# A fused two-layer vision block on one Trainium2 core: the scan stored by pairs of directions, a mixer worked three images deep, a transform stage driven by a list of steps, gates for two images at once

## The chip, the cores and the metric

The kernel runs on one core of a Trainium2 chip, in one launch. The core has five engines that take their instructions from queues of their own: PE (TensorE, matmuls and transposes, with PEld for its weight loads), DVE (VectorE), ACT (ScalarE), POOL (GpSimd) and SP (SyncE, which here only issues DMAs). Engines wait for one another through semaphores that the program counts by hand. The metric is the device time of one execution in microseconds (us), smaller is better; the median of several runs is quoted, and next to it one execution that the hardware profiler recorded.

## What is computed

Input: x of 4 images x 256 channels x 32 x 32 (L = 1024 positions an image). All is fp32.

```python
# layer 0: a Mamba-like mixer over four directions, Di = 512, N = 16, R = 16
xin, z = split(layernorm(x) @ w_in);  xc = silu(conv3x3(xin) + b_conv)
xs   = [rows, columns, rows reversed, columns reversed] of xc     # 4 directions
dt, Bs, Cs = split(einsum(xs, w_xproj));  dt = softplus(w_dt @ dt + b_dt)
h    = exp(dt * A) * h + (dt * x) * B                             # scan over L
ys   = sum_n h * C  (+ Ds * xs)
y    = ys[0] + turn(ys[1]) + flip(ys[2]) + turn(flip(ys[3]))      # one sum, row order
x    = x + (resid + (layernorm(y) * silu(z)) @ w_out)
# layer 0, second half: softly mixed experts; the expert weights come from
w    = softmax(mean(layernorm(x), images) @ Wr + br)
x    = x + sum_e w[:, e] * expert_e(layernorm(x))
# layer 1: 2-D DCT of layernorm(x) over the 32 x 32 positions, added to x
x    = x + dct_h(dct_w(layernorm(x)))
# layer 1, second half: softmax over 8 experts, the best 2 kept, gated sum
x    = x + sum_top2 gate * expert(layernorm(x))
```

## The kernel before

The program is a row of stages that follow one another in time; a stage begins when the one before it has ended on all engines: front, **scan**, **mix**, soft (the mixed experts), **dct**, dispatch, moe, **combine**. The order on each engine is written out by hand, as one function per engine and stage. The change touches the four stages in bold.

**Scan** (`scan_stage`). An image is 16 groups: 4 directions (stored in the order rows, rows reversed, columns, columns reversed, so the first two share one reading order and the last two the other) times 4 channel blocks of 128. A group is 16 units, one for each state n; a unit is one DVE scan over 128 x 1024 (L926). Six of the states make their product with B on POOL (L878) and with C on DVE (L934); the other ten make the first on PE (L679) and the second on POOL (L885). PE sums the 16 products of a group into one PSUM tile (L699, `yps`), and in the next group this tile is drained into `yacc`, which holds one image in SBUF: by ACT for the four groups of the first direction (L813, a copy), by DVE for the other twelve (L947, an addition). After the second direction SP stores `yacc` to `turn_d` and loads it back with rows and columns exchanged (in group 8 of each image, at n = 6 and n = 10; `s_out`, `s_back`); after the fourth it stores the sum to `ysum_d`. Once per direction, in the third group of the direction before, PE makes the next `xdbl` (L640, 48 rows for dt, B and C); SP writes its B and C rows to `rows_d`, from which each unit's rows are fetched by DMA, broadcast over the partitions. SP's queue is in order: what it waits for holds up the fetches behind it.

**Mix** (`mix_stage`). For each image: load y, layernorm over channels (DVE L1156, L1160, normalised by DVE L1168), transpose (PE L1053), affine (ACT L1114), product with silu(z) (POOL L1147), projection with w_out plus xu (PE L1065 and L1067, 8 blocks of 128 positions into a PSUM tile of 8), copy out (ACT L1120), token layernorm (DVE L1176 to L1189), transpose back (PE L1077), copy (DVE L1196). The average over images is summed on DVE into `fs`, and the logits are made from it at the end. SP loads the next y when the transposes of the image before last are done, the next sz when the product is done, the next xu when the projection is done.

**Dct** (`dct_stage`). For each image: layernorm (DVE L1720, ACT L1662), the transform along w (PE L1611), copied out by ACT (L1670), stored and loaded back with rows and columns exchanged (SP L1593, L1598), the transform along h (PE L1620), the sum with x (DVE L1746), layernorm (ACT L1675), transposes and router logits (PE L1630, L1638), and the gate (exp on ACT L1689, some 14 DVE operations, L1756 to L1786). PE takes in turn w(i), route(i-2), h(i-1), and each of the three has a PSUM buffer of its own.

**Combine** (`combine_stage`). 64 gathers on POOL (L2225), two for each of 32 blocks of 128 tokens; each block has a semaphore that ACT and DVE wait for (32 for the two).

## Time and profile before

| | us |
|---|---|
| runs: median (lowest to highest, n = 3) | 5050.8 (5046.79 to 5052.74) |
| the profiled execution: its own time / its span | 5064.14 / 5062.3 |
| scan, from the start of its groups to its last drain | 3020.4 |
| mix | 183.1 |
| dct | 166.2 |
| combine | 92.3 |
| busy over the span: PE / PEld / DVE / ACT / POOL | 83% / 72% / 74% / 54% / 61% |
| mean granted TensorE clock | 0.927 |

Read it thus: the profiled execution is 13.3 us longer than the median of the runs, and 1.8 us of it lie outside its span. The rest of the span belongs to stages that the change leaves alone. The shares of busy time are averages over eight stages, so each stage is read by itself below.

### The profile page before, as it was taken

The numbers are of one execution on the slowest core, as the hardware profiler recorded it, in microseconds if no ns is written. First come the engines' busy times: TensorE is split into PE (matmuls) and PEld (weight loads), VectorE is DVE, ScalarE is ACT, GpSimd is POOL, SyncE is SP. The second block draws the span as 40 slices with busy tenths as digits, with TensorE's granted clock in tenths as the row PEclk, the third lists the DMA queues.
The fourth block names the chain that finished last, engine by engine and source line by source line (L and its number), as shares of the span: only waits on it lengthen the run. The fifth ranks groups of instructions, "written<-read, shape, count | busy, mean of one in ns | idle before, by whom it ended". The sixth has DMA issues, their size and how long they took to land. (4 is left out here: it accounts for less than half of the span.)

```text
span 5062.3 us, 75857 instructions
## 1 busy us (share of the span) xinstructions
PE 4190.1 (83%) x28528; PEld 3641.4 (72%) x28528; DVE 3729.0 (74%) x3404; ACT 2741.9 (54%) x4272; POOL 3085.0 (61%) x1487
## 2 busy tenths in 40 slices
PE   8778888888888888888888888676999963399995
PEld 4367777777777777777777777665888853399994
DVE  5679989999989999999999989763333333266663
ACT  5567556566556557556556646323444432265562
POOL 0079989989988999889899889630000001533335
PEclk9999999999989999999999999887999975699996
DMA  2456676566576666666666666533000031455553
GB/s 109 186 202 217 200 242 219 198 228 225 203 227 224 208 218 224 219 216 218 227 208 221 234 199 209 178 144 134 9 5 8 9 80 47 149 193 182 182 191 106
DMA packets 260391, 872.73 MB, mean 172 GB/s; under 512 B 28090, under 2 KB 65986, under 8 KB 251074
## 3 DMA queue, kind: packets, MB, share of 16 engines
q1 hardware_dynamic: 242418, 764.46, 44.6%
q0 software_dynamic: 17664, 104.12, 5.7%
q8 instruction: 198, 3.24, 0.3%
q14 instruction: 111, 0.91, 0.1%
HBM read 778.29 MB, written 90.18 MB: 172 GB/s over the span
## 5 line engine op out<-in xcount | busy, mean ns | idle before, releaser
L885 POOL TENSOR_TENSOR sc_hc<-sc_hst,sc_crow 128x1024 f32<-128x1024 f32 x640 | 1508.2, 2364 | 301.0 <-DVE sc_hst L926 272.0
L926 DVE TENSOR_TENSOR_SCAN sc_hst<-sc_da,sc_ring 128x1024 f32<-128x1024 f32 x640 | 1446.3, 2276 | 164.3 <-PE sc_ring L679 65.7
L679 PE MATMUL sc_ring<-sc_table,sc_ut 128*128 128x128 f32 x10240 | 1331.0, 286 | 95.8 <-DVE sc_hc L934 41.0
L679 PEld LDWEIGHTS sc_ring<-sc_table,sc_ut 128*128 128x128 f32 x10240 | 1263.7, 201 | 146.7 <-issue 114.9
L699 PE MATMUL sc_yps<-sc_ident,sc_hc 128*128 128x128 f32 x8192 | 1068.3, 281 | 304.7 <-POOL sc_hc L885 304.7
L699 PEld LDWEIGHTS sc_yps<-sc_ident,sc_hc 128*128 128x128 f32 x8192 | 938.5, 144 | 409.4 <-POOL sc_hc L885 359.9
L878 POOL TENSOR_TENSOR sc_dbx<-sc_dtx,sc_brow 128x1024 f32<-128x1024 f32 x384 | 909.9, 2370 | 0.1
L806 ACT ACTIVATE sc_da<-sc_dt,sc_nega 128x1024 f32<-128x1024 f32 x640 | 726.4, 1142 | 304.2 <-DVE sc_hst L926 301.8
L926 DVE TENSOR_TENSOR_SCAN sc_ring<-sc_ring,sc_dbx 128x1024 f32<-128x1024 f32 x384 | 874.0, 2276 | 8.6 <-POOL sc_dbx L878 6.8
L806 ACT ACTIVATE sc_ring<-sc_dt,sc_nega 128x1024 f32<-128x1024 f32 x384 | 427.6, 1114 | 701.8 <-DVE sc_hst L926 428.3
L934 DVE TENSOR_TENSOR sc_hc<-sc_ring,sc_crow 128x1024 f32<-128x1024 f32 x384 | 470.2, 1224 | 53.9 <-DMA sc_crow<-scratch_rows 28.2
L761 ACT ACTIVATE sc_table<-sc_ident,sc_bt 128x128 f32<-128x128 f32 x1280 | 410.7, 388 | 0.0
L1709 POOL MEMSET dc_eps<- 128x1 f32 x1 | 0.1, 98 | 635.4 <-POOLq L1255 635.4
L2075 PE MATMUL mo_up<-mo_xt,mo_w13s 128*128 128x256 f32 (+1 forms) x2880 | 351.9, 283 | 12.5 <-DVE mo_xt L2150 12.5
L2075 PEld LDWEIGHTS mo_up<-mo_xt,mo_w13s 128*128 128x128 f32 (+1 forms) x2880 | 340.7, 177 | 18.2 <-DVE mo_w13s L2145 12.9
L2040 POOL TENSOR_TENSOR mo_w2s<-mo_w,mo_w2s 128x1536 fp32r<-128x1536 f32 x40 | 139.4, 3484 | 305.5 <-ACT mo_w2s L2107 305.5
L864 POOL TENSOR_TENSOR sc_dt<-sc_dt,sc_dtx 128x1024 f32<-128x1024 f32 x64 | 151.8, 2371 | 259.0 <-ACT sc_dtx L785 259.0
L2168 DVE TENSOR_TENSOR mo_hidf<-mo_act,mo_up 128x256 f32<-128x256 f32 x240 | 100.8, 420 | 226.6 <-ACT mo_act L2124 209.3
L1413 ACT ACTIVATE so_h1f<-so_ap,so_bnt,so_bns 128x512 f32<-128x512 f32 x128 | 99.7, 779 | 273.3 <-PE so_ap L1323 263.3
L1492 DVE SCALAR_TENSOR_TENSOR keep_residual<-so_yp,keep_router,keep_residual 128x256 f32<-128x256 f32 (+1 forms) x256 | 111.4, 479 | 170.2 <-PE so_yp L1346 170.2
L1472 DVE TENSOR_TENSOR so_h<-so_h1f,so_h 128x512 fp32r<-128x512 f32 x128 | 88.6, 692 | 198.9 <-ACT so_h L1413 198.9
L1346 PE MATMUL so_yp<-so_wo,so_h 128*128 128x256 f32 x1024 | 231.2, 379 | 0.0
(217 smaller groups left out, 5069.7 us busy)
## 6 DMA issues: line engine op xcount, KB each, us to landing
sc_crow<-scratch_rows SPq DMA_DIRECT2D x1024, 512.0 KB, 4.7
sc_brow<-scratch_rows SPq DMA_DIRECT2D x96, 512.0 KB, 5.9
sc_src<-scratch_xc SPq DMA_DIRECT2D x64, 512.0 KB, 5.5
scratch_sorted<-so_zero SPq DMA_DIRECT2D x40, 256.0 KB, 3.5
mo_xr<-scratch_sorted SPq DMA_DIRECT2D x40, 256.0 KB, 8.5
scratch_y<-mo_yo SPq DMA_DIRECT2D x40, 256.0 KB, 8.4
scratch_sz<-fr_sz SPq DMA_DIRECT2D x4, 2048.0 KB, 6.5
scratch_xc<-fr_xco SPq DMA_DIRECT2D x4, 2048.0 KB, 7.5
```

The costliest lines, as they stand in the source:

```text
L679: mm = pe.matmul(out[:, t * P:(t + 1) * P], ut[:, g % 2, t, :], table[:, r, t, :], start=True, stop=True)
L699: mm = pe.matmul(yps[:, t, :], hc[:, U % HCS, t * P:(t + 1) * P], ident[:], start=(n == 0 and k != 0 and t % 4 == 0), stop=(n == NST - 1), ...
L761: op = act.activation(table[:, r, t, :], ident[:], ACT.Identity, scale=bt[:, kq % 2, t, n:n + 1])
L806: act.activation(out, dt[:, g % 2, :], ACT.Exp, scale=nega[:, k, c, n:n + 1]).then_inc(s_da, 1)
L864: pool.tensor_tensor(d, d, x, ALU.add).then_inc(s_dt, 1)
L878: pool.tensor_tensor(dbx[:, r % DBXS, :], dtx[:, g % 2, :], brow[:, v, :], ALU.mult).then_inc(s_db, 1)
L885: pool.tensor_tensor(hc[:, U % HCS, :], hst[:, grank(U) % HS, :], crow[:, U % CRING, :], ALU.mult).then_inc(s_hg, 1)
L926: dve.tensor_tensor_scan(ordered(out), ordered(decay), ordered(inputs), 0.0, ALU.mult, ALU.add).then_inc(s_h, 1)
L934: dve.tensor_tensor(hc[:, U % HCS, :], tile("x", U), crow[:, U % CRING, :], ALU.mult).then_inc(s_hv, 1)
L1346: mm = pe.matmul(yp[:, t, :], h2[:, e % 2, k, t * P:(t + 1) * P], wo[:, e, k, :], start=(k == 0), stop=(k == CB - 1))
L2040: pool.tensor_tensor(w2s[k][:, 1, :], w2[k][:], w2s[k][:, 0, :], ALU.subtract).then_inc(s_w2lo, 1)
L2075: mm = pe.matmul(up[0:SIZE[q], q % BANKS, which, :], w13s[k2][:, a, col:col + SIZE[q]], xt[:, k2, b, c, :], start=(c == 0 and n == 0), sto ...
```

## The change

- **Scan by pairs.** `xdbl` is made for two directions at once (112 rows, the second direction from row 64), every eighth group in place of every fourth. A *pair* is two directions that share a reading order. Its first direction is drained by ACT, its second by DVE. Each pair is stored by itself in `ysum_d[2, B, L, DI]`: the first plainly with one DMA, the second with rows and columns exchanged with four. `turn_d`, and its loading back, are gone.
- **Mix.** y comes in two parts (`y`, `yc`), each loaded in two halves; DVE adds them block by block (L1209 after), with the statistics behind each addition. The normalising of y and of the tokens, and the copies of the transposed tokens, move from DVE to ACT; the product with silu(z) moves from POOL to DVE (L1238 after). `ya` is a ring of 4 half blocks, `outp` a ring of 3 pairs of blocks, `yg` double. Transposes of image i+1 stand ahead of the projection of image i. The logits are summed over the images in PSUM.
- **Dct.** One PSUM ring of three tiles serves all kinds; PE follows the list STEPS; `gw` and `xw` hold all four images; the copy after the first transform moves from ACT to DVE; the gate is made for two images at once (128 x 1024 elements an operation), all gates at the end.
- **Combine.** One semaphore for two token blocks.

The diff, cut to what the steps below speak of:

```diff
+    ROWS = MEMBER + 2 * NST + R
+    PAIR = 2 * DB
...
         def drained(eng, g):
-            b, gs = g // IMG, g % IMG
-            if gs < DB:
-                eng.wait_ge(s_dra, DB * b + gs + 1)
-            else:
-                eng.wait_ge(s_drd, (IMG - DB) * b + gs - DB + 1)
+            eng.wait_ge(s_drd if g % PAIR >= DB else s_dra, DB * (g // PAIR) + g % DB + 1)
+        def stored(eng, pq):
+            eng.wait_ge(s_yst, 16 * (5 * (pq // 2) + pq % 2))
...
-                if n == 6 and gs == 0 and b > 0:
+                if n == 6 and g > 0 and g % PAIR == 0:
                     drained(sp, g - 1)
-                    store(b - 1)
-                if n == 6 and gs == 2 * DB:
-                    drained(sp, g - 1)
-                    sp.dma_start(turn_d.rearrange("(t p) d -> p t d", p=P), yacc[:]).then_inc(s_out, 16)
-                if n == 10 and gs == 2 * DB:
-                    sp.wait_ge(s_out, 16 * (b + 1))
-                    for w in range(4):
-                        sp.dma_start(yacc[w * W:(w + 1) * W], columns(turn_d, w)).then_inc(s_back, 16)
+                    store(g // PAIR - 1)
                 if U >= CRING:
                     wait_hc(sp, U - CRING)
...
+            def store(pq):
+                rows = ysum_d[pq % 2, pq // 2]
+                if pq % 2 == 0:
+                    sp.dma_start(rows.rearrange("(t p) d -> p t d", p=P), yacc[:]).then_inc(s_yst, 16)
+                else:
+                    for w in range(4):
+                        sp.dma_start(columns(rows, w), yacc[w * W:(w + 1) * W]).then_inc(s_yst, 16)
...
-                    if g % DB == 2 and g + 2 < NG:
+                    if g % PAIR == PAIR - 2 and g + 2 < NG:
+                                xproj(g // PAIR + 1, h, range(part * DB // 2, (part + 1) * DB // 2))
...
-                if n == 1 and g > 0 and (g - 1) % IMG < DB:
+                if n == 1 and g > 0 and (g - 1) % PAIR < DB:
...
-                if n == 1 and g > 0 and (g - 1) % IMG >= DB:
+                if n == 1 and g > 0 and (g - 1) % PAIR >= DB:
...
+                for h in range(2):
+                    if i >= 2 and h == 0:
+                        sp.wait_ge(s_yt, VT * (i - 1))
+                    sp.dma_start(y[:, i % 2, h * HB:(h + 1) * HB], half(ysum_d[0, i], h)).then_inc(s_y[i % 2][h], 16)
+                    if i > 0:
+                        sp.wait_ge(s_ys, TB * (i - 1) + HB * (h + 1))
+                    sp.dma_start(yc[:, h * HB:(h + 1) * HB], half(ysum_d[1, i], h)).then_inc(s_yc[h], 16)
...
+            for i in range(B):
+                sp.wait_ge(s_yg, VT * (i + 1))
                 if i + 1 < B:
-                    sp.wait_ge(s_yt, VT * i)
-                    y_in(i + 1)
-                sp.wait_ge(s_yg, VT * i)
-                sp.dma_start(sz[:], sz_d[i]).then_inc(s_sz, 16)
-                sp.wait_ge(s_out, TB * i)
-                sp.dma_start(xu[:], xu_d[i]).then_inc(s_xu, 16)
+                    sp.dma_start(sz[:], sz_d[i + 1]).then_inc(s_sz, 16)
+                if i + 2 < B:
+                    y_in(i + 2)
+                sp.wait_ge(s_out, TB * (i + 1))
+                if i + 1 < B:
+                    sp.dma_start(xu[:], xu_d[i + 1]).then_inc(s_xu, 16)
...
+            turns(0)
             pe.wait_ge(s_w, 16 * 4)
             for i in range(B):
-                turns(i)
+                if i + 1 < B:
+                    turns(i + 1)
                 if i > 0:
                     turn_back(i - 1)
                 project(i)
+                if i > 0:
+                    logits(i - 1)
...
+            def normalise(i):
+                act.wait_ge(s_nma, i + 1)
+                for t in range(TB):
+                    act.activation(y[:, i % 2, t, :], y[:, i % 2, t, :], ACT.Identity, scale=rs[:, 0, t:t + 1],
+                                   bias=nm[:, 0, t:t + 1]).then_inc(s_yn, 1)
+                    if n >= YA:
+                        act.wait_ge(s_yg, n - YA + 1)
...
-                    pool.tensor_tensor(part(yg, v), part(ya, v), part(sz, v), ALU.mult).then_inc(s_yg, 1)
...
+                    dve.tensor_tensor(y[:, i % 2, t, :], y[:, i % 2, t, :], yc[:, t, :], ALU.add).then_inc(s_ys, 1)
+                    if t > 0:
+                        stat(i, t - 1)
...
+            def gate(i):
+                dve.wait_ge(s_sz, 16 * i + 16)
+                if i >= 2:
+                    dve.wait_ge(s_out, TB * (i - 1))
+                for v in range(VT):
+                    n = VT * i + v
+                    dve.wait_ge(s_yb, n + 1)
+                    dve.tensor_tensor(part(yg[:, i % 2], v), ya[:, n % YA, :], part(sz, v), ALU.mult).then_inc(s_yg, 1)
...
-            normalise(0)
+            gate_scales(0)
+            stats(1)
+            gate(0)
+            gate_scales(1)
             for i in range(B):
+                if i + 2 < B:
+                    stats(i + 2)
                 if i + 1 < B:
+                    gate(i + 1)
+                if i + 2 < B:
+                    gate_scales(i + 2)
                 token_stats(i)
+                token_scales(i)
...
+    STEPS = (("w", 0), ("w", 1), ("w", 2), ("h", 0), ("w", 3), ("h", 1), ("r", 0), ("h", 2), ("r", 1), ("h", 3),
+             ("r", 2), ("r", 3))
+    TILES3 = 3
...
+        freed = {"w": s_g, "h": s_x3, "r": s_tn}
+        order = [(k, i, h) for k, i in STEPS for h in range(2)]
+        def tile(k, i, h):
+            return ring[:, order.index((k, i, h)) % TILES3, :]
+        def wait_tile(eng, k, i, h):
+            at = order.index((k, i, h)) - TILES3
+            if at >= 0:
+                k0, i0, h0 = order[at]
+                eng.wait_ge(freed[k0], 2 * i0 + h0 + 1)
...
+            def out_w(i):
+                if i >= 2:
+                    dve.wait_ge(s_gst, 16 * (i - 1))
+                for h in range(2):
+                    dve.wait_ge(s_wp, 2 * i + h + 1)
+                    dve.tensor_copy(g[:, i % 2, h * HB:(h + 1) * HB, :], rows("w", i, h)).then_inc(s_g, 1)
...
+            for i in range(B):
+                stats(i, 0)
+                scales(i, 0)
+                if i > 0:
+                    out_w(i - 1)
+            residual(0)
+            out_w(B - 1)
+            for i in range(1, B):
+                residual(i)
+            for k in range(B // 2):
+                softmax_numerator(k)
+                gate(k)
...
-                act.wait_ge(s_y[t], 32)
+                act.wait_ge(s_y[t // 2], 32 * TOP)
```

How the change moves instructions, at three places. First SP's queue in mix, before: the names are `mx_y` (the scan's sum), `mx_sz` (silu of z), `mx_xu` (the residual input); what an instruction waits for stands in brackets.

```order
L1033 DMA mx_xu<-scratch_xu 128x2048
L1027 DMA mx_y<-scratch_ysum 128x8x512
L1027 DMA mx_y<-scratch_ysum 128x8x512 [waits mx_gate_turned]
L1040 DMA mx_sz<-scratch_sz 128x4096 [waits mx_gated]
L1042 DMA mx_xu<-scratch_xu 128x2048 [waits mx_projected]
L1027 DMA mx_y<-scratch_ysum 128x8x512 [waits mx_gate_turned]
```

The same queue now, from the load of the first image's xu on:

```order
L1046 DMA mx_xu<-scratch_xu 128x2048
L1050 DMA mx_sz<-scratch_sz 128x4096 [waits mx_gated]
L1036 DMA mx_y<-scratch_ysum 128x4x512 [waits mx_gate_turned]
L1039 DMA mx_yc<-scratch_ysum 128x4x512 [waits mx_gate_sum]
L1036 DMA mx_y<-scratch_ysum 128x4x512
L1039 DMA mx_yc<-scratch_ysum 128x4x512 [waits mx_gate_sum]
L1055 DMA mx_xu<-scratch_xu 128x2048 [waits mx_projected]
L1050 DMA mx_sz<-scratch_sz 128x4096 [waits mx_gated]
```

The load of y for the image after next stood ahead of that of sz and waited for the transposes of an image; now it stands behind the load of sz, which waits for the whole product of an image, and it has two parts.

Second, DVE in mix now, from the end of the second image's statistics to the start of the third's (`mx_yg` is the product with silu(z), `mx_ya` what ACT's affine step makes):

```order
L1215 BN_AGGR mx_mv<-mx_bst 128x2 x7
L1238 TENSOR_TENSOR mx_yg<-mx_ya,mx_sz 128x512 [waits mx_gate_affine,mx_sz_in]
L1238 TENSOR_TENSOR mx_yg<-mx_ya,mx_sz 128x512 [waits mx_gate_affine] x7
L1226 RECIPROCAL mx_rs<-mx_sd 128x8 [waits mx_gate_normed,mx_gate_dev]
L1228 SCALAR_TENSOR_TENSOR mx_nm<-mx_mv,mx_rs 128x8 [waits mx_gate_rdev]
L1209 TENSOR_TENSOR mx_y<-mx_y,mx_yc 128x512 [waits mx_y_columns_in0,mx_y_in00,mx_gate_dev]
```

Before, the product was on POOL, and DVE's order held no instruction that waits for the affine step; now the first image's product stands between the statistics of the second image and of the third, and the second image's product behind those of the third.

Third, PE in dct (`dc_wps`, `dc_hps`, `dc_tnp` are the PSUM tiles of the three kinds), before:

```order
L1611 MATMUL dc_wps<-dc_v,dc_dctw 128x256 x16
L1620 MATMUL dc_hps<-dc_gw,dc_dcth 128x256 x8
L1611 MATMUL dc_wps<-dc_v,dc_dctw 128x256 x8
L1630 MATMUL dc_tnp<-keep_identity,keep_tokens 128x128 x16
L1638 MATMUL dc_lgp<-dc_rw,dc_tnb 128x8 x16
L1620 MATMUL dc_hps<-dc_gw,dc_dcth 128x256 x8
L1611 MATMUL dc_wps<-dc_v,dc_dctw 128x256 x8
```

and now:

```order
L1675 MATMUL dc_ring<-dc_v,dc_dctw 128x256 x24
L1683 MATMUL dc_ring<-dc_gw,dc_dcth 128x256 x8
L1675 MATMUL dc_ring<-dc_v,dc_dctw 128x256 x8
L1683 MATMUL dc_ring<-dc_gw,dc_dcth 128x256 x8
L1692 MATMUL dc_ring<-keep_identity,keep_tokens 128x128 x16
L1699 MATMUL dc_lgp<-dc_rw,dc_tnb 128x8 x16
L1683 MATMUL dc_ring<-dc_gw,dc_dcth 128x256 x8
L1692 MATMUL dc_ring<-keep_identity,keep_tokens 128x128 x16
```

Three transforms along w are issued first in place of two, and the fourth stands ahead of the first image's transposes and logits, where it stood behind them and behind the second transform along h.

## Rows read from the trace of the kernel before

**Rows 1.** Stretches scan, mix, dct: length; each engine's busy us; clock, DMA share, GB/s.

```profile
245.00:3265.40 3020.40, 2580.50 (x19840) 2317.64 (x19840) 2786.59 (x1462) 1845.88 (x2689) 2688.18 (x1152) 0.96 0.64 215
3279.80:3462.90 183.10, 124.31 (x568) 105.65 (x568) 102.26 (x225) 39.17 (x60) 41.01 (x34) 0.77 0.32 118
4099.60:4265.80 166.20, 85.18 (x320) 66.22 (x320) 60.67 (x212) 58.25 (x105) 0.13 (x2) 0.64 0.33 77
```

**Rows 2.** Same view: eight groups of the scan, drain to drain.

```profile
653.02:705.31 52.29, 40.29 (x308) 37.53 (x307) 43.82 (x25) 31.76 (x53) 41.69 (x18) 0.90 0.85 266
705.31:752.04 46.73, 38.44 (x297) 35.80 (x297) 44.09 (x24) 22.60 (x21) 42.22 (x19) 0.93 0.57 192
752.04:798.63 46.59, 45.05 (x332) 36.44 (x331) 43.81 (x24) 23.68 (x24) 41.63 (x18) 1.00 0.60 194
798.63:843.86 45.23, 35.58 (x297) 32.94 (x296) 43.70 (x24) 35.93 (x69) 41.97 (x19) 1.00 0.72 245
1775.73:1823.07 47.34, 39.99 (x321) 37.24 (x320) 42.74 (x24) 31.95 (x56) 41.10 (x19) 0.96 0.76 254
1823.07:1867.52 44.45, 37.06 (x312) 34.56 (x311) 43.01 (x23) 23.60 (x23) 42.58 (x19) 1.00 0.57 202
1867.52:1914.63 47.11, 46.20 (x344) 37.80 (x343) 42.25 (x23) 24.49 (x25) 41.41 (x19) 1.00 0.57 194
1914.63:1959.79 45.16, 38.24 (x324) 35.81 (x322) 42.47 (x23) 36.21 (x68) 41.96 (x19) 1.00 0.74 243
```

**Rows 3.** Groups by line, whole run: busy us, mean ns; idle before, releasers.

```profile
L640 PE MATMUL sc_ring<-sc_src,sc_wx 128*48 128x512 f32 x256 | 123.5, 607 | 25.5 <-DMA sc_src<-scratch_xc 25.5
...
L947 DVE TENSOR_TENSOR sc_yacc<-sc_yps,sc_yacc 128x1024 f32<-128x1024 f32 x48 | 57.5, 1199 | 1.2 <-PE sc_yps L699 1.2
...
L813 ACT ACTIVATE sc_yacc<-sc_yps 128x1024 f32<-128x1024 f32 x16 | 16.2, 1012 | 4.7 <-PE sc_yps L699 4.6
```

**Rows 4.** DVE timeline, two waits: start, length, in brackets the idle time.

```profile
582.32 2.29 DVE L926 TENSOR_TENSOR_SCAN sc_hst<-sc_da,sc_ring 128x1024 f32<-128x1024 f32 x1 [2.24 <-issue]
...
686.33 1.23 DVE L934 TENSOR_TENSOR sc_hc<-sc_ring,sc_crow 128x1024 f32<-128x1024 f32 x1 [7.54 <-DMA sc_crow<-scratch_rows]
```

**Rows 5.** Last line of the view of tile mx_y: its loads.

```profile
DMA to landing us min/median/max: 8.9/9.2/20.0
```

**Rows 6.** Timeline of mix, the same columns.

```profile
3283.43 24.86 SPq L1027 DMA_DIRECT2D mx_y<-scratch_ysum  x2
3290.90 4.84 DVE L1156 BATCH_NORM_STATS2 mx_bst<-mx_y 128x6 f32<-128x512 f32 x8 [25.51 <-DMA mx_br<-br_in]
...
3305.68 3.04 ACT L1114 ACTIVATE mx_ya<-mx_tps,mx_ong 128x512 f32<-128x512 f32 x4 [0.42 <-PE mx_tps L1053]
...
3307.73 1.89 PE L1065 MATMUL mx_outp<-mx_wout,mx_yg 128*128 128x256 f32 x8
...
3309.46 0.59 PE L1067 MATMUL mx_outp<-mx_xu,keep_identity 128*128 128x256 f32 x2
...
3344.08 3.30 PE L1065 MATMUL mx_outp<-mx_wout,mx_yg 128*128 128x256 f32 x8
```

**Rows 7.** Windows within mix, at a slow and a fast stretch of PE.

```profile
3343.80:3347.30 3.50, 3.50 (x12) 2.92 (x11) 3.30 (x8) 0.00 (x0) 0.00 (x0) 0.55 0.74 318
3347.30:3363.00 15.70, 15.70 (x76) 13.79 (x75) 3.86 (x10) 1.84 (x4) 0.00 (x0) 1.00 0.00 1
```

**Rows 8.** Timeline of dct.

```profile
4130.90 2.76 PE L1620 MATMUL dc_hps<-dc_gw,dc_dcth 128*128 128x256 f32 x8 [2.29 <-DMA dc_gw<-scratch_g]
...
4144.35 4.04 ACT L1675 ACTIVATE keep_tokens<-keep_residual,dc_nm,dc_rs 128x256 f32<-128x256 f32 x8 [0.47 <-DVE dc_nm L1738]
...
4252.18 6.99 PE L1638 MATMUL dc_lgp<-dc_rw,dc_tnb 128*128 128x8 f32 x32 [0.69 <-ACT dc_tnb L1684]
...
4260.76 0.69 DVE L1767 TENSOR_TENSOR dc_tie<-dc_pr 128x512 f32<-128x512 f32 x1
...
4265.09 0.22 DVE L1786 TENSOR_TENSOR keep_gates<-dc_pr,dc_sm 128x64 f32<-128x64 f32 x1
```

More of the change, by code:

```diff
@@ L727, in _ @@
                                 part = n - XP_AT[h]
-                                xproj(g // DB + 1, h, range(part * DB // 2, (part + 1) * DB // 2))
+                                xproj(g // PAIR + 1, h, range(part * DB // 2, (part + 1) * DB // 2))
+                    if g % DB == 2 and g + 2 < NG:
                         if n == BT_AT:
@@ L1077, in turn_back, with logits @@
                         mm = pe.transpose(tbp[:, u % 2, t * P:(t + 1) * P],
-                                          tnt[:, h * (TB // 2) + t, c * P:(c + 1) * P], ident[:])
+                                          tnt[:, h * HB + t, c * P:(c + 1) * P], ident[:])
                     mm.then_inc(s_tb, 1)
+            def logits(i):
+                pe.wait_ge(s_tn, 2 * CB * (i + 1))
+                for t in range(TB):
+                    for c in range(CB):
+                        mm = pe.matmul(lgp[:, t, :], tn[:, c, i * L + t * P:i * L + (t + 1) * P], wr[:, c, :],
+                                       start=(i == 0 and t == 0 and c == 0), stop=False, skip_group_check=True)
+                return mm
@@ L1086, in _ @@
                 project(i)
+                if i > 0:
+                    logits(i - 1)
             turn_back(B - 1)
             pe.wait_ge(s_cst, 2)
-            pe.wait_ge(s_fs, 4)
             for t in range(TB):
-                for c in range(CB):
-                    pe.matmul(lgp(t), fs[:, c, t * P:(t + 1) * P], wr[:, c, :],
-                              start=(c == 0), stop=False)
-                mm = pe.matmul(lgp(t), ones[0:1, :], br[:], start=False, stop=True)
-            mm.then_inc(s_lg, 1)
+                pe.matmul(lgp[:, t, :], ones[0:1, :], br[:], start=False, stop=False, skip_group_check=True)
+            logits(B - 1).then_inc(s_lg, 1)
             pe.wait_ge(s_sm, 5)
@@ L1121, in residual, with token_norm @@
+            def token_norm(i):
                 act.wait_ge(s_mw, i + 1)
                 act.activation(sd[:, 1, :], mv[:, 1, :, 1], ACT.Sqrt, bias=eps[:]).then_inc(s_sdb, 1)
+                act.wait_ge(s_nmb, i + 1)
+                if i > 0:
+                    act.wait_ge(s_tb, 2 * CB * i)
+                for t in range(TB):
+                    act.activation(tnt[:, t, :], x1[:, i * TB + t, :], ACT.Identity, scale=rs[:, 1, t:t + 1],
+                                   bias=nm[:, 1, t:t + 1]).then_inc(s_tnt, 1)
@@ L1124, in _, with turned @@
+            def turned(i):
+                for u in range(2 * CB):
+                    h, c = u // CB, u % CB
+                    act.wait_ge(s_tb, 2 * CB * i + u + 1)
+                    act.activation(tn[:, c, i * L + h * (L // 2):i * L + (h + 1) * (L // 2)], tbp[:, u % 2, :],
+                                   ACT.Copy).then_inc(s_tn, 1)
             act.wait_ge(s_cst, 2)
+            deviation(0)
+            normalise(0)
             act.wait_ge(s_w, 16 * 4)
-            deviation(0)
+            affine(0)
@@ L1640, in route @@
+                    mm.then_inc(s_tp, 1)
+                for h in range(2):
+                    pe.wait_ge(s_tn, 2 * i + h + 1)
+                    for t in range(h * HB, (h + 1) * HB):
+                        for c in range(CB):
+                            mm = pe.matmul(logits(i // 2)[:, i % 2 * TB + t, :], tnb[:, c, t * P:(t + 1) * P], rw[:, c, :],
+                                           start=(c == 0), stop=(c == CB - 1))
                 mm.then_inc(s_lg, 1)
             pe.wait_ge(s_w, 16 * 4)
-            for i in range(B + 2):
-                if i < B:
+            for k, i in STEPS:
+                if k == "w":
@@ L2208, in combine_stage @@
         s_out = [sem(f"stored{k}") for k in range(2)]
-        s_y = [sem(f"y_in{t}") for t in range(TOKEN_BLOCKS)]
+        s_y = [sem(f"y_in{k}") for k in range(TOKEN_BLOCKS // 2)]
         block = ctx.enter_context(nc.Block())
```

519 lines of the change are left out of this document (237 added, 282 removed).

## The prediction

> **What bounds the kernel now.** I read the windows by stage first, since the stages follow one another and a gain in one is not eaten by the next. Scan is 3020.4 us of a span of 5062.3, with DVE busy 2786.6 (92%), POOL 2688.2 (89%) and PE 2580.5 (85%): three engines near their limit, DVE the nearest. In mix (183.1) the busiest engine is PE with 124.3, and in dct (166.2) again PE with 85.2, at a mean clock of 0.64; DMA is busy a third of the time in both: these two are bound by a chain of waits [rows 1].
>
> Next, eight groups of the scan, from one drain to the next. The reader is to see two things. The group that holds the turn of the half sum takes 52.29, the group in the same place that holds a plain store 47.34, while DVE is busy 43.82 and 42.74 in them. And groups drained by DVE (the first four rows) take 0.1 to 2.3 longer than the same groups drained by ACT (the last four), but for the third, where PE makes `xdbl`: there PE is busy 45.05 of 46.59 and 46.20 of 47.11, so that PE bounds it whoever drains [rows 2]. Single waits confirm it: DVE stands 7.54 for a C row that sits in SP's queue behind the turn, and 2.24 with "issue" where PE makes `xdbl` [rows 4].
>
> **Scan: what goes and what comes.** (a) The turn. It is one group per image, and 52.29 − 47.34 = 4.95 [rows 2]; four images give 19.8. The new store of the first pair stands in its place and is one DMA of SP, as the old store out was; what falls away is the reload and the wait for it. (b) Drains. L947 takes 1.199 of DVE and is called 48 times; 16 calls go to ACT (L813, 1.012), which is busy 22.6 to 36.2 of a group's 45 to 52 us [rows 2, 3]. That is 19.2 of DVE. (c) `xdbl` is made every eighth group: 123.5 of PE in 16 groups, 7.7 each [rows 3]; eight such groups go, each with the 2.24 wait [rows 4]. The matmuls keep 512 moving columns, so I price the wider one like the old.
>
> Gains (b) and (c) fall on the same groups. Four old groups from the turn on take 52.29 + 46.73 + 46.59 + 45.23 = 190.84. The new ones are drained by ACT, the third makes no `xdbl` any more, and they should be like 47.34, 44.45, 47.11 − 2.24 and 45.16 = 181.82: 9.0 less [rows 2, 4]. The other group of an image that makes no `xdbl` any more, the third one, was drained by ACT already; it can gain between nothing and the 2.24, and I take 1.5, nearer the wait that is seen. That is 10.5 an image, **−42** in all. The least that I can see is (a) alone, −20; the most, if all freed groups came down to 44.45, about −60. The queue of SP gets two row stores in place of one each eighth group; they are behind C rows that are four units ahead, and I price them at nothing; without that cover they cost one DMA issue, under 1 us, eight times.
>
> **Mix: a longer chain.** Count from the first load. A y of 2.1 MB alone lands after 8.9; the second one, issued at 3283.43 with 7.9 MB in flight or ahead, 20.0 later, that is 23.6 after the start [rows 5, 6]. The slope is (23.6 − 8.9)/5.8 MB = 2.53 us a MB, behind 3.6 fixed. That is what a load costs; the change makes each image's 2.1 MB into 4.2.
>
> The steps now: the halves of image 0 land at 9 and 14; DVE adds and takes statistics, 8 × (0.69 + 0.61), the addition priced like L1767 on the same 128x512 and the statistics like L1156 [rows 6, 8]: 19.4, with the small operations 22.3. ACT normalises, 8 × 0.76 (L1114) [rows 6], 28. Image 1 (11 MB in all) lands at 31, its statistics end at 37, the product of image 0 on DVE, 8 × 0.69, at 42.7. Only now does SP issue sz(1) and y(2), 6.3 MB: 62.3. The product of image 1 is behind the statistics of image 2 in DVE's order, so at 68 at the earliest; the transposes of image 1 need its product, since `ya` is a ring of four; and the projection of image 0 is behind those transposes in PE's order. It starts at 72. Before, it started at 27.8 (3307.73 against 3279.9) [rows 6].
>
> One projection is 8 × (1.89 + 0.27) = 17.3 (the xu part lies partly in the tail of the first) [rows 6]: 89. Then xu(1), sz(2), y(3), 7.3 MB, 111; statistics 117; product and transposes of image 2, 121.5; turning back 3; projection 1 from 124.5 to 141.8. Then xu(2) and sz(3), 3.1 MB, to 153; product and transposes, projection 2 from 158.5 to 175.8; token layernorm 7 (statistics, small operations, 4.04 of ACT as L1675) [rows 8], turning back 3, projection 3 from 185 to 202.6; again 7 and 3, logits 4 to 7 [rows 8], softmax 5: 222 against 183.1 [rows 1]. **+40**, between +25 (loads as fast as single ones, product ready sooner) and +55 (one projection of the four at half clock).
>
> **Dct.** The first transform along h starts at 31.3 before and now, since the store and the load back stand ahead of it [rows 8]. Behind it the fourth transform along w and the second along h run on, to about 54. From then an image takes: tokens on ACT (4.04, with DVE's sum and statistics ahead, 9.4 together), the copy of the transposed halves 2, logits 4 to 7, the next transform along h, 2 × 2.76 and a wait of 1.2 = 7: 22 to 25 [rows 8]. After the last tokens (106 to 110) two more copies and logits follow; ACT's list makes the first exp only behind the last copy, at some 125. A gate is five operations of 1.2 (twice the elements of L1767's 0.69; L947 has 1.199 for 128x1024) and eight of 0.22, some 9 with its exp [rows 3, 8]; two in a row end at 143, against 166.2 [rows 1]. **−23** (−12 if the logits all take 6.99 and the copies wait for tokens; −32 if the first gate lies under the last image).
>
> **Combine.** ACT's and DVE's operation on the next-to-last block, about 0.5 each (an eighth of L1675's 4.04) [rows 8], now waits for the last gather: **+0.6**. No other edit touches a wait that ends a stage.
>
> **Sum.** −42 + 40 − 23 + 0.6 = −24.4. On the profiled execution 5064.1 − 24.4 = 5039.7; that execution is 13.3 above the median of the runs, so for a median I take 5050.8 − 24.4 = **5026**. About 0.2%, 10 us, is what can be told from no change.
>
> **Rivals.**
> *A: mix loses nothing.* If the loads hide and PE alone bounds, an image costs PE 17.3 + 3 × 4 = 30: 40 to the first projection, four times 30, 20 at the end, 180, or −3. Then −42 − 3 − 23 = −68: 4983. For it speaks that mix already has 32% of its DMA time busy [rows 1]; against it DVE's order, by which a product waits for the statistics of an image two further on. 0.17.
>
> *B, on the other side: the projections run at PE's lower level.* In the same stage, the eight matmuls of a projection block take 1.89 at first and 3.30 at the start of the next image, where the granted clock is 0.55, near the 1.2 GHz level [rows 6, 7]. The new order leaves PE idle for some 35 us ahead of each projection. 1.41 more a block, 32 blocks, is 45: −24 + 45 = +21, 5072. It takes back the gain from 17 blocks on, and is slower by 0.2% from 24. The trace speaks against it in that the 15.7 us right behind that one slow block are at 1.00, the 2.4 GHz level [rows 7]: the slow spell is short. 0.11. The Trainium skill ("TensorE: Matmul & The Clock Gate", section "HAM oscillation — how this bites in real kernels") says that bursts of matmuls with waits for DMA between them run at the lower level again and again; by that rule B would hold for all four projections. The trace agrees for the first block behind a gap and not for those behind it.
>
> *C: scan yields one part only.* If PE and POOL, 85% and 89% busy, take over as the bound as soon as DVE has less to do, (b) and (c) give nothing; or the turn's group stays long because the store alone blocks the C rows, and only (b) counts: −20 or −19. Total −2: 5049, the same as before. 0.17. The Trainium skill ("Perfetto Trace Analysis", section "Identifying the Most-Contended Engine") says that the engine with the highest occupancy is to be improved first; by that only DVE's 16 drains of 1.2 would count, −19. The rows agree that DVE is the busiest, and show a group of 52.29 with no more DVE time than its neighbour of 47.34.
>
> **From these to the numbers.** The forecast has 0.55 (its own range 4999 to 5050, from the three stages' bounds, not all at one end), A 0.17, C 0.17, B 0.11. The range 4972 to 5065 holds nearly all of the forecast and C, two thirds of A, a third of B: 0.55 + 0.16 + 0.11 + 0.04 = 0.86. Below 5040.7 lie some 0.47 of the forecast, A, and 0.03 of C: faster 0.67. Between lie the rest of the forecast and most of C: same 0.20. B and the tails: slower 0.13.
>
> **What would show it.** Scan: groups 8 of an image at about 47, no long wait for a C row behind a store, `xdbl` matmuls in eight groups; wrong if the groups drained by ACT are no shorter. Mix: the first projection at some 72 with PE idle ahead of it, waiting for transposes whose copies wait for the product; wrong if it starts before 45. Dct: the first exp behind the last copy, the end at about 143. The prediction fails above all if mix's chain is shorter, since this is the only loss that I count.

## The result and the profile after

The kernel after takes 5002.47 us (median of 4 runs, 4999.06 to 5013.47) against 5051.77 for the kernel before: a ratio of 0.9896, 95% interval 0.9879 to 0.9914, so 49 us less where 24 were forecast. The profiled execution has a span of 5011.7 against 5062.3: 50.6 less.

First the same stretches of the kernel after (scan, mix, dct), with the columns of rows 1.

```profile
243.59:3202.30 2958.71, 2488.38 (x19712) 2293.87 (x19712) 2767.12 (x1446) 1853.49 (x2690) 2687.39 (x1152) 0.96 0.64 217
3216.43:3442.94 226.51, 136.62 (x664) 119.88 (x664) 79.72 (x213) 86.78 (x140) 0.23 (x2) 0.70 0.35 133
4078.35:4215.40 137.05, 75.44 (x320) 67.26 (x320) 65.38 (x190) 44.00 (x83) 0.13 (x2) 0.66 0.40 94
```

Mix is 43.4 longer than in [rows 1] (+40 forecast) and dct 28.6 shorter counted to the last gate, 165.7 then (−23 forecast). Scan, counted from the first drain to the last so that both kernels are cut alike, takes 2870.6 after and 2933.7 before: −63.1, where −42 was forecast and −60 was the bound. Of the 26 us by which the forecast missed, 21 are in the scan and 5.6 in dct; in mix 3.4 go the other way, and all other stages together are some 3 shorter than forecast.

Second, groups 8 to 11 of the first image, drain to drain; before they are the first four of [rows 2].

```profile
651.90:696.60 44.70, 35.67 (x299) 33.04 (x298) 43.36 (x24) 31.65 (x54) 41.51 (x18) 1.00 0.75 258
696.60:743.48 46.88, 38.75 (x302) 36.32 (x301) 42.72 (x23) 23.51 (x22) 42.34 (x19) 0.93 0.55 192
743.48:789.15 45.67, 39.69 (x310) 37.11 (x309) 42.90 (x23) 23.69 (x24) 41.53 (x18) 0.93 0.56 196
789.15:833.18 44.03, 35.88 (x302) 33.46 (x301) 42.19 (x23) 36.06 (x66) 41.13 (x19) 1.00 0.72 247
```

They sum to 181.28; the prediction had 181.82, but that the sum fits is luck: singly they were to be 47.34, 44.45, 44.87 and 45.16. The group of the turn is at 44.70, and PE's busy time in the third has fallen from 45.05 to 39.69. Over all four images these groups take 179.98 in the mean against 190.86 before, 10.9 less an image where 9.0 were forecast; the third groups of an image go from 47.11 to 44.39, 2.7 less where 1.5 were forecast; and 8.7 of the 63.1 lie in groups that were priced at nothing. The list of what DVE waited for in the scan says more: first the kernel before, then after (us in total, times, longest).

```profile
DVE sc_hst L926 <- ACT sc_ring L806: 54.0, 33, 2.2
DVE sc_hst L926 <- issue: 41.3, 42, 2.3
DVE sc_hst L926 <- PE sc_ring L679: 35.5, 59, 2.1
DVE sc_hc L934 <- DMA sc_crow<-scratch_rows: 28.2, 6, 7.5
```

```profile
DVE sc_hst L928 <- ACT sc_ring L808: 49.0, 31, 2.2
DVE sc_hst L928 <- PE sc_ring L680: 42.9, 55, 2.3
...
DVE sc_hst L928 <- issue: 13.3, 34, 1.2
...
DVE sc_hc L936 <- DMA sc_crow<-scratch_rows: 1.0, 1, 1.0
```

Late C rows fell from 28.2 to 1.0. The waits that the profile calls "issue", which stood in the groups that make `xdbl` [rows 4], fell from 41.3 to 13.3, though seven of these 15 groups are left; a part of that stands under PE now, 42.9 for 35.5. Under "issue" the profile names nobody, but the wait of 2.24 in [rows 4] was for PE: the scan begins at 582.32, 0.10 after the end of the matmuls L679 that make its product (from 580.17, 2.05 long). Which part of the change shortened these waits is the first question of the experiments.

Third, mix after, at the place of [rows 6] (timeline).

```profile
3253.77 5.09 DVE L1238 TENSOR_TENSOR mx_yg<-mx_ya,mx_sz 128x512 f32<-128x512 f32 x8
...
3259.28 0.42 SPq L1036 DMA_DIRECT2D mx_y<-scratch_ysum  x1
...
3272.46 1.29 DVE L1209 TENSOR_TENSOR mx_y<-mx_y,mx_yc 128x512 f32<-128x512 f32 x2 [13.28 <-DMA mx_yc<-scratch_ysum]
...
3283.82 5.09 DVE L1238 TENSOR_TENSOR mx_yg<-mx_ya,mx_sz 128x512 f32<-128x512 f32 x8
3284.57 1.44 ACT L1145 ACTIVATE mx_ya<-mx_tps,mx_ong 128x512 f32<-128x512 f32 x2 [16.11 <-DVE mx_yg L1238]
...
3285.40 1.97 PE L1067 MATMUL mx_tps<-keep_identity,mx_y 128*128 128x128 f32 x8 [15.71 <-ACT mx_ya L1145]
...
3287.16 2.86 PE L1081 MATMUL mx_outp<-mx_wout,mx_yg 128*128 128x256 f32 x8
```

Read it from the end: the first projection (3287.16, 70.7 after the stage's start at 3216.43) comes behind transposes that waited 15.71 for an affine copy (3284.57), which waited for the product of image 1 (3283.82), which stood behind the statistics of image 2 (3272.46, after 13.28 of waiting for a load); the loads of image 2 were issued from 3259.28 on, when the product of image 0 had ended. That is the chain of the prediction, link by link.

Fourth, the end of dct after, the counterpart of [rows 8].

```profile
4195.00 1.02 ACT L1737 ACTIVATE dc_tnb<-dc_ring 128x1024 f32<-128x1024 f32 x1 [0.62 <-PE dc_ring L1692]
4196.04 1.28 ACT L1742 ACT_TABLE_LOAD   x1
4197.34 0.31 ACT L1742 ACTIVATE dc_pr<-dc_pr 128x128 f32<-128x128 f32 x1
4197.68 0.29 DVE L1821 TENSOR_REDUCE dc_sm<-dc_pr 128x16 f32<-128x128 f32 x1 [17.72 <-ACT dc_pr L1742]
...
4215.11 0.29 DVE L1846 TENSOR_TENSOR keep_gates<-dc_pr,dc_sm 128x128 f32<-128x128 f32 x1
```

DVE idles 17.72 for the first exp, which stands behind the last copy in ACT's list, and then makes both gates in a row.

### The profile page after: what moved, and what is told of

Read it like the earlier page. It is cut to its first block and busy times, and to the rows that moved or that the text cites. A ratio compares the mean times of both kernels' runs of the same rounds, so it can differ in the third digit from the quotient of the medians.

```text
span 5011.7 us, 75695 instructions
## 1 busy us (share of the span) xinstructions
PE 4096.9 (82%) x28496; PEld 3636.0 (73%) x28496; DVE 3690.9 (74%) x3354; ACT 2779.7 (55%) x4330; POOL 3043.4 (61%) x1455
## 3 DMA queue, kind: packets, MB, share of 16 engines
q1 hardware_dynamic: 242418, 764.59, 44.5%
```

## The experiments

Each was profiled once and timed against the kernel before on the same chip; the ratio is to those runs, with its 95% interval. "Scan" below is the stretch from the first drain to the last. One caution for it: seven profiled executions with the very same scan code (after and six experiments outside the scan) gave 2870.6, 2846.4, 2866.6, 2870.0, 2860.6, 2860.1 and 2863.1, of which after's is the longest, so a difference of some 10 in this sum, by itself, shows nothing. Where it matters I add the lengths of the groups concerned (means over four images), which differ far less.

### The scan, one part at a time

**Drains by DVE again.**

```diff
-            eng.wait_ge(s_drd if g % PAIR >= DB else s_dra, DB * (g // PAIR) + g % DB + 1)
+            b, gs = g // IMG, g % IMG
+            if gs < DB:
+                eng.wait_ge(s_dra, DB * b + gs + 1)
+            else:
+                eng.wait_ge(s_drd, (IMG - DB) * b + gs - DB + 1)
...
-                if n == 1 and g > 0 and (g - 1) % PAIR < DB:
+                if n == 1 and g > 0 and (g - 1) % IMG < DB:
...
+                if g % PAIR < DB:
+                    dve.tensor_copy(out, yps[:]).then_inc(s_drd, 1)
```

> The kernel after, but the third direction of each image (groups 8 to 11) is drained by DVE with a copy, as before, not by ACT. From the first drain of the scan to the last the kernel after takes 2870.6 us and the one before 2933.7. Theory (DVE bounds the whole scan, so each us that it is busy longer is a us more): 16 copies of 1.2, +19, 2890 in this stretch. Rival (PE and POOL are as near their limit, so the drains cost nothing): 0 to +5.

Scan 2886.7, +16.1; ratio 0.9941 (0.9925 to 0.9958) against after's 0.9896. Of the +16.1, 15.7 lie in the four groups of an image that hold these drains. DVE's 19.2 come back nearly whole: the drains did cost time, and PE and POOL did not take over as the bound.

**xdbl per direction again.**

```diff
-                    if g % PAIR == PAIR - 2 and g + 2 < NG:
+                    if g % DB == 2 and g + 2 < NG:
...
+                at = slice(MEMBER * (kq % 2), MEMBER * (kq % 2) + 2 * NST + R)
+                act.activation(halves(xdbl[at, :])[:, h, :], tile("xproj", kq, h)[at, 0:L // 2],
```

> The kernel after, but xdbl is made once per direction again (the matmuls as wide as after, but every fourth group in place of every eighth; of each result only one direction's rows are copied). Theory (a group that makes xdbl is bound by PE, and its price is what the third and the eleventh groups lost, 2.7 and 2.4): eight groups, +20, 2891 in the stretch from first to last drain, and the gain is in those groups alone. Rival (the price of the prediction, 1.5 to 1.7 a group): +13. Rival (xdbl lies under other work, and those groups are shorter for another reason): 0 to +5.

Scan 2877.0, +6.4; ratio 0.9909 (0.9893 to 0.9926). The third groups go from 44.39 to 45.90, the eleventh from 44.98 to 45.67; before they took 47.11 and 47.41, so 1.51 of 2.72 and 0.69 of 2.43 come back. My theory of the moment, 20 for the pairing, falls.

**Both undone** (the two edits above together).

> The kernel after with both of these undone (DVE drains groups 8 to 11, xdbl per direction): in the scan only the turn of the half sum is gone against the kernel before. The prediction's price of the turn, 4.95 an image, gives 2933.7 - 20 = 2914 in the stretch from first to last drain. Theory now (the turn cost what DVE waited for late C rows, 28.2 in all): 2906. If the three parts are independent, the three sums agree: about 2910.

Scan 2890.9; ratio 0.9961 (0.9948 to 0.9974). That is 42.8 below the kernel before, with (as I thought) only the turn gone, and no theory had so much. The groups that make `xdbl` gave the clue: they were 45.89, 45.37, 46.17 and 46.34 here and 47.11, 46.99, 47.41 and 47.09 before, though both make it in all four (the fourth is a mean over three images, as the last image has nothing left to make: 15 groups in all). The one difference in these matmuls is their number of weight columns: 112 against 48. So the next run set it back.

**48 columns again** (with xdbl per direction; to be compared with that run).

```diff
-                    mm = pe.matmul(out, wx[:, kq // 2 % 2, c, :],
+                    mm = pe.matmul(out, wx[:, kq // 2 % 2, c, at],
```

> The kernel of the run that makes xdbl once per direction, but with 48 columns of weights a matmul, as before, in place of 112; all else of it is unchanged (2877.0 from first to last drain of the scan). Theory (matmuls of 48 columns break the row of 128-column ones: the next weights are loaded only when the matmul has ended, 0.33 more for each of the four blocks of a group that makes xdbl): 16 such groups grow by 1.2 to 1.3, +20, 2897, and the weight load behind an xdbl block begins at its end, not under it. Rival (the width costs nothing, and those groups were longer before because of the drains and stores around them): 0 to +3.

Scan 2890.5, +13.5; ratio 0.9926 (0.9907 to 0.9945) against 0.9909. The two intervals overlap, so the times alone don't show it. Of the four groups that make `xdbl`, three grow by 1.18, 1.22 and 1.22; the eleventh doesn't (45.28 against 45.67), though ACT drains it as it does the third. That is less than the 20 expected, and why the eleventh doesn't grow stays open.

**Only the turn gone** (all three undone: the scan differs from that of the kernel before in the turn alone, with a plain store in its place).

> The kernel after with three things undone in the scan: DVE drains groups 8 to 11, xdbl is made per direction, and its matmuls have 48 columns. The scan then differs from the kernel before in the turn alone, which is gone. From first to last drain before takes 2933.7. Theory (the turn costs what DVE waits for late C rows, 28): 2906, the ninth groups of an image at 45 in place of 51.6, and the groups that make xdbl as long as before, 47. Theory of the prediction (4.95 an image): 2914. Rival (the width is nothing, and the 42.8 between before and the run with only the turn gone and 112 columns are all the turn): 2891.

Scan 2911.2; ratio 0.9992 (0.9981 to 1.0003). The turn is worth 22.5, near the prediction's 20; the ninth groups are at 45.17 (51.56 before). The groups that make `xdbl` are back at 47.07, 46.59, 48.02 and 47.13, and DVE's "issue" waits at their old size, here with 48 columns, then with 112:

```profile
DVE sc_hst L934 <- ACT sc_ring L814: 54.6, 34, 2.2
...
DVE sc_hst L934 <- issue: 41.8, 45, 2.3
```

```profile
DVE sc_hst L933 <- ACT sc_ring L813: 68.3, 45, 2.2
...
DVE sc_hst L933 <- issue: 7.6, 20, 1.0
```

The 34.2 us of "issue" that go are not all won: 13.7 of them come back as waits for ACT. From this run to that with 112 columns and nothing else changed, the scan falls by 20.3 (2911.2 to 2890.9), 19.4 of it in those 15 groups, and the ratio from 0.9992 to 0.9961, with intervals that don't touch. PE's weight loads show how. First the timeline of the kernel before (48 columns), one of four blocks of such a group, then that of the run with 112 (PEld rows are weight loads, PE rows matmuls; a row that joins several of one kind has the start of the first).

```profile
1132.47 1.92 PE L640 MATMUL sc_ring<-sc_src,sc_wx 128*48 128x512 f32 x4
...
1133.37 0.12 PEld L640 LDWEIGHTS sc_ring<-sc_src,sc_wx 128*48 128x48 f32 x1 [0.31 <-issue]
...
1134.31 1.86 PEld L679 LDWEIGHTS sc_ring<-sc_table,sc_ut 128*128 128x128 f32 x16 [0.82 <-issue]
1134.32 2.05 PE L679 MATMUL sc_ring<-sc_table,sc_ut 128*128 128x128 f32 x16
...
1136.30 1.06 PE L640 MATMUL sc_ring<-sc_src,sc_wx 128*48 128x512 f32 x2
```

```profile
1120.00 1.88 PE L644 MATMUL sc_ring<-sc_src,sc_wx 128*112 128x512 f32 x4
...
1121.29 0.19 PEld L684 LDWEIGHTS sc_ring<-sc_table,sc_ut 128*128 128x128 f32 x1 [0.25 <-issue]
...
1121.71 1.95 PE L684 MATMUL sc_ring<-sc_table,sc_ut 128*128 128x128 f32 x16
...
1123.50 1.02 PE L644 MATMUL sc_ring<-sc_src,sc_wx 128*112 128x512 f32 x2
```

With 112 columns the weights of the block that follows are loaded at 1121.29, under the matmuls, 0.42 before they are used. With 48 they are loaded at 1134.31, only as the last narrow matmul ends, after 0.82 of idling. From the start of one narrow block to the next it is 3.83 against 3.50, which is also the median of all such distances in either run: 0.33 a block, four blocks a group, 15 groups, 20 us of PE, and in these groups DVE waited for PE. Why the load is held back no run shows.

**The first pair stored by four DMAs**, to see whether the group that I took as the measure of a store was long for its four DMAs.

```diff
+                    for w in range(4):
+                        sp.dma_start(rows.rearrange("(t p) d -> p t d", p=P)[w * W:(w + 1) * W],
+                                     yacc[w * W:(w + 1) * W]).then_inc(s_yst, 16)
```

> The kernel after, but the first pair is stored by four DMAs of 32 partitions each (still in plain order), as many as the second pair's store has. Theory (the prediction took a group with a four-DMA store, 47.34, for what a group with a one-DMA store would take; SP needs 1.4 to issue each of the four, and the C rows behind them come late): the ninth groups go from 44.9 to 46 or 47, +5 to +9 in all. Rival (that group is long for what else changes between two images): the ninth groups stay at 44.9, 0.

Scan 2866.7; ratio 0.9914 (0.9893 to 0.9934); the ninth groups 45.16 against 44.88. The rival holds: the number of DMAs costs next to nothing, and the first group of an image (46.17) is longer for another reason, which was not looked for.

**The dt matmuls over 96 rows in place of 16**, for half of the directions.

```diff
-                rows = slice(MEMBER * m + 2 * NST, MEMBER * m + 2 * NST + R)
+                rows = slice(MEMBER * m + 2 * NST, MEMBER * m + 2 * NST + R) if m else slice(0, MEMBER + 2 * NST)
```

> The kernel after, but the dt matmuls of the first direction of each pair run over 96 rows of xdbl (their weights are zero but for the 16 rows of dt) in place of 16. Theory (a matmul of few rows breaks the row of full ones as one of few columns does; around the dt matmuls the starts of the kernel after are 0.24 further apart in sum than elsewhere): those 32 blocks lose these gaps, 8 of PE, and in the groups where PE is not what DVE waits for this is worth nothing, so 0 to -8 in the scan. Rival (these gaps have another reason): the starts stay as far apart.

From the start of the matmul ahead of a dt block to the start of the one behind it the median is 2.115 with 16 rows, in after as in the 32 blocks that stay here, and 1.831 in the 32 that changed, so 0.28 a block: few rows hold up the row of matmuls as few columns do. But the scan is 2864.8 and the ratio 0.9912 (0.9893 to 0.9931): no gain that can be told. I take it that these blocks hold nobody up; no run shows that.

### Mix and dct

**The product ahead of the next statistics on DVE.**

```diff
-                if i + 2 < B:
-                    stats(i + 2)
                 if i + 1 < B:
                     gate(i + 1)
                 if i + 2 < B:
+                    stats(i + 2)
                     gate_scales(i + 2)
```

> The kernel after, but in mix DVE makes the product of image i+1 ahead of the statistics of image i+2. Mix takes 226.5 after and 183.1 before. Theory (the first projection waits for a product that stands behind statistics that wait for a load): first projection at 59 in place of 70.7 from the stage's start, mix about 200. Rival (twice the y is the price, through DMA): 220 to 227.

First projection at 54.3, mix 207.0; ratio 0.9872 (0.9855 to 0.9888).

**The loads of sz and y ahead of the wait for a projection on SP.**

```diff
-                sp.wait_ge(s_out, TB * (i + 1))
-                if i + 1 < B:
-                    sp.dma_start(xu[:], xu_d[i + 1]).then_inc(s_xu, 16)
+                if i > 0:
+                    sp.wait_ge(s_out, TB * i)
+                    sp.dma_start(xu[:], xu_d[i]).then_inc(s_xu, 16)
```

> The kernel after, but in mix SP waits for the projection of image i-1 and loads xu only behind the loads of sz and y that the product of image i sets free, in place of ahead of them. Theory (the loads of sz and y are late because they stand in SP's queue behind a wait for a projection): first projection unchanged at 71, second at 105 in place of 123.5, mix about 202. Rival (DMA volume is the price): 220 to 227.

First projection at 71.1, second at 108.5, mix 210.2; ratio 0.9859 (0.9842 to 0.9875). In both runs the volume of data is that of after, and 16 to 20 us go: the order was a good part of the price. What the doubled y costs by itself is tried below.

**Both** (the two edits above together).

> The kernel after with both changes of order in mix (the product ahead of the next statistics on DVE, the loads of sz and y ahead of the wait for a projection on SP). Theory (the two orders are the whole loss, and PE bounds what is left, some 28 an image): first projection at 59, second at 87, mix about 185, 40 less than after, all of the loss gone. Rival (half or more of the loss is the doubled y itself): 205 or more.

First projection at 55.1, but the second at 97.1, mix 205.2, not 185; ratio 0.9855 (0.9838 to 0.9871). The two gains overlap, and a new wait has come, within the first projection (ACT's copy out, DVE's statistics behind it, PE):

```profile
3285.94 5.74 ACT L1135 ACTIVATE mx_y<-mx_y,mx_nm,mx_rs 128x512 f32<-128x512 f32 x8 [0.47 <-DVE mx_nm L1228]
3291.59 1.53 ACT L1151 ACTIVATE keep_residual<-mx_outp 128x512 f32<-128x512 f32 x3
3292.20 2.06 DVE L1245 BATCH_NORM_STATS2 mx_bsu<-keep_residual 128x6 f32<-128x256 f32 x6 [6.29 <-ACT keep_residual L1151]
...
3292.22 3.78 PE L1081 MATMUL mx_outp<-mx_wout,mx_yg 128*128 128x256 f32 x8 [6.29 <-ACT keep_residual L1151]
```

PE stands 6.29 for a PSUM pair that ACT would have copied out, had it not been normalising the image after next. The block behind this wait takes 3.78 in place of 1.89, at a granted clock of 0.50, the 1.2 GHz level.

**ACT's copies out ahead of that normalising, too.**

```diff
+                residual(i)
                 if i + 2 < B:
                     deviation(i + 2)
                     normalise(i + 2)
-                residual(i)
                 token_norm(i)
```

> The kernel with both changes of order in mix (205.2 there), and in addition ACT copies the projection out ahead of normalising the image after next, not behind it. Theory (with the first two orders mended, the next wait is PE's in the projection, 6.3 for a PSUM tile that ACT frees only behind a normalising that waits for statistics): no wait inside the first projection, second projection at 92 in place of 97, mix 190 to 197. Rival (what is left is the doubled y on DVE and DMA): 203 to 206.

Second projection at 93.0, mix 199.5, just outside the 190 to 197; ratio 0.9846 (0.9828 to 0.9864). The wait is gone, and 27 of the 43 that mix had lost are back.

**One part of y**, for what is left.

```diff
-                    sp.dma_start(yc[:, h * HB:(h + 1) * HB], half(ysum_d[1, i], h)).then_inc(s_yc[h], 16)
-                    dve.tensor_tensor(y[:, i % 2, t, :], y[:, i % 2, t, :], yc[:, t, :], ALU.add).then_inc(s_ys, 1)
```

> The kernel with all three changes of order in mix (199.5 there), and in addition the second part of y is neither loaded nor added in mix: the stage works on half of the sum, and 8.4 MB of loads and 32 additions fall away. Theory (what is left of the loss sits ahead of the first projection, which starts at 55 and not at 28, and the spacing of the projections, 38, is a chain of PE, ACT and DVE without the loads): first projection at 43, spacing as before, mix about 187. Rival (the doubled y also stretches the later images): 175 or less.

Projections start at 40.7, 78.8, 116.9 and 143.6, in the run before at 55.2, 93.0, 130.8 and 157.5: the spacing stays at 38, 38 and 27, and mix is 185.9. So the doubled y costs 14, all of it ahead of the first projection.

**The first exp ahead of the last copy in dct.**

```diff
+            exps(0)
             turned_copy(B - 1)
-            for k in range(B // 2):
-                exps(k)
+            exps(1)
```

> The kernel after, but in dct ACT makes the exp of the first two images ahead of the last image's copies, not behind them. Dct takes 137.1 after. Theory (the first gate waits for an exp that stands behind the last copy in ACT's list): the first gate moves under the last image's logits, the end is set by the last logits and one gate, 132 to 133. Rival (the gates are bound by the logits anyway): 137.

Dct 132.8, as expected; ratio 0.9897 (0.9877 to 0.9918), which can't be told from after's. The stage shows the 4, the total is too coarse for it.

**All three orders of mix, the early exp, and the 96 rows**, the edits shown above together.

> The kernel after with all changes of order in mix (DVE, SP and ACT), the early exp in dct and the dt matmuls over 96 rows. Theory: the sum of the parts, mix 190 to 197 (-30 to -36), dct -4, scan 0 to -8: 4955 to 4970 for after's 5002. Rival (mix keeps most of its loss): 4980 or more.

4971.78 (4966.1 to 4975.79), ratio 0.9829 (0.9813 to 0.9845): shorter than both kernels by more than the spread of the runs, and just above the 4955 to 4970 that the theory gave. Its stages:

```profile
3206.09:3405.53 199.44, 134.97 (x664) 117.55 (x664) 80.12 (x213) 86.55 (x140) 0.23 (x2) 0.72 0.40 150
4040.76:4173.01 132.25, 75.03 (x320) 66.90 (x320) 65.48 (x190) 43.99 (x83) 0.13 (x2) 0.67 0.42 97
```

## Why the prediction was wrong, step by step

**The step that failed** is one clause of the scan's part (c): "The matmuls keep 512 moving columns, so I price the wider one like the old." It priced the widening from 48 to 112 columns at nothing, and the runs show −20.3 for it alone (−13.5 where the drains are moved first). The chain of runs, one part at a time, from first to last drain:

| step | scan | worth | the prediction |
|---|---|---|---|
| before | 2933.7 | | |
| the turn gone | 2911.2 | −22.5 | −20 |
| 112 columns in place of 48 | 2890.9 | −20.3 | 0 |
| xdbl for two directions at once | 2886.7 | −4.2 | together −22 |
| 16 drains from DVE to ACT | 2870.6 | −16.1 | |

Each row is the difference of two single profiles, so −4.2 can't be told from nothing; for the width, the groups that make `xdbl` (−19.4) and the ratios say the same. The worth of a part also hangs on the order in which the parts are taken: by the run with 48 columns the drains come first with −20.7 (2911.2 to 2890.5), then the width with −13.5 and `xdbl` with −6.4. Either way the width is the largest miss. The other three sum to −42.8 by the table, where the prediction had −42, and to −49.6 by the other order, so that so close a fit is in part luck.

The waits of 2.24 [rows 4] were there, but I took them for the price of the matmuls, so that they would go only where `xdbl` went. Much of it was the narrow matmuls among full ones, and that went in all 15 groups, the seven that keep `xdbl` too. (One of the 16 sets of [rows 3] stands ahead of the first group; eight go, as was priced.) For the same reason the pairing itself was worth little. The Trainium skill has a rule that I didn't weigh: "TensorEngine Tiling (Array Packing)" gives column tiling as the use for weights of up to 64 columns (section "Performance Considerations") and says that a change of tiling mode drains TensorE (section "Key Properties"). The trace would fit such a drain: with 48 columns the next weights load after 0.82 of idling, with 112 under the matmuls. That these matmuls ran in another mode, and that 64 is the border, no run shows.

**The turn**: right, in place and nearly in size, though its group came to 44.9 and not to the 47 that a group with the other store has. **The drains**: right in that they count (16.1 of the 19.2 of DVE), so rival C is out. The Trainium skill's "Perfetto Trace Analysis" (section "Identifying the Most-Contended Engine") says to improve the engine with the highest occupancy first. The trace agrees that DVE was that engine (92%), but the drains are a quarter of the 63.1; that they alone would count was my reading and not the page's.

**Mix**: right link by link. Projections were forecast at 72, 124.5, 158.5 and 185 and started at 70.7, 123.5, 157.2 and 183.9; the end came at 226.5 for 222, for the most part as I had left out the bias matmuls (3.58) ahead of the last logits. Rival A (no loss) is out. Rival B (the lower clock) is out: in three of the four projections the first block is slow, 2.86, 2.06 and 2.60 at granted clocks of 0.66, 0.92 and 0.72, and all later ones take 1.89 at 1.00. The Trainium skill ("TensorE: Matmul & The Clock Gate", section "HAM oscillation — how this bites in real kernels") tells of short bursts of matmuls that start at the lower level after every wait for DMA. The trace agrees for the first block of these three projections; the seven blocks behind it are at full clock.

**Dct**: the mechanism was right (the first exp behind the last copy, two gates in a row), at 119.0 in place of 125 and 137.1 in place of 143: the first transform along h started at 28.1 rather than 31.3, its store going out 16.2 after the stage's start (4094.51 less 4078.35), 19.5 before, and the second one ended at 48.9 rather than 54. I put the earlier store down to the third PSUM tile, by which the second half of the first transform needn't wait for the copy of the first half (before, PE waits 1.21 for that copy); no run tried it. The next two transforms along h were 22.7 and 23.3 apart, for 22 to 25.

**Combine**: +0.3.

## What to carry to other kernels

Where a matmul changes only its number of weight columns or rows, look at the weight loads around it, not only at its own duration: here a narrow one among full ones made the next load wait. Price such a gap in every place where it stands, also where the work itself stays. And where a stage is deepened to several images, write down for each in-order list (DVE, SP, ACT) what stands ahead of the wait that ends last: three such places in mix, mended by moving lines, gave back 27 us (226.5 to 199.5).

## What was not expected of the hardware

A block of 48-column matmuls between full ones costs 0.33 us more than the same block with 112 columns (3.83 against 3.50 from start to start), as the full weights behind it are not loaded under it; 16 rows in place of 96 cost 0.28 a block. Seven profiled executions of the same scan code, 2846 to 2871 us long, differ by up to 24 us, some of it in single groups that take one of two lengths (the fourth ones of an image, 44.5 or 46.1).
